# A graph layer with a dense part: the dense tiles begin one step earlier, in a step of their own ahead of block 0

## The chip, the cores and the metric

The kernel runs on one core of a Trainium2 chip. The metric is the device time of one execution in microseconds (us). The engines are named as in the profile: PE is TensorE (PEld its weight loads), DVE is VectorE, ACT is ScalarE, POOL is GpSimd, SP is SyncE, whose only work here is to start transfers.

## The reference, cut to what matters

```python
proj = jnp.einsum('ni,rio->nro', nfeat, relation_weight)      # 50000 nodes, 10 relations, 64 features
t_r, h_r = proj[src, etype], proj[dst, etype]                 # 25000 edges, sorted by dst
att = jnp.sum(t_r * jnp.tanh(h_r + efeat), axis=-1)
a = softmax of att over the edges that share a dst
h_nb = segment_sum(nfeat[src] * a[:, None], dst)
out = leaky_relu((nfeat + h_nb) @ res_fc_w.T) + leaky_relu(nfeat * h_nb @ res_fc2_w.T)
return layernorm(x + out, axis=-1)
```

Most nodes have no edge. For those h_nb is zero and the output is layernorm(x + leaky_relu(x @ res_fc_w.T)): the dense part computes this for all 50000 rows, and the rows that have edges are written over later.

## The kernel before, in words

**Two kinds of work.** The edges lie in 196 columns of 128, put together in 25 blocks of 8 columns (the last has 4). The rows of x lie in 49 dense tiles of 1024 rows. All engines follow one list of steps, s = -1 to 28, each engine with its own instruction order written out by hand. Step s works at block s (relation products), block s-1 (attention), block s-2 (outputs), block s-3 (norm), and at the three dense tiles 3s+3, 3s+4 and 3s+5 (the function `tiles(s)`). So step -1 has dense tiles 0 to 2 and nothing of a block but the transposes that prepare block 0 (`turn_in(0)`, the last thing of PE in that step). Step 15 has the last dense tile, 48.

**A dense tile.** PE transposes it (`dense_turn`, L553), ACT copies it out (L672), PE multiplies (`dense_y`, L560), ACT applies the relu (L677), DVE adds (L974), sums (L979) and centres (L984), ACT squares (L684), DVE sums the squares (L989). For the three tiles of a step together ACT takes roots (`roots`, L730, with a table load for Sqrt ahead of it and one for Exp behind it, L731), DVE the reciprocal (`inverse_roots`, L996), and ACT scales (`dense_norm`, L691, eight pieces a tile). SP stores the tile. The third tile of a step is finished in the step after (it is called DP there). `dred_done`, `sqrt_done`, `rec_done` and `dmul_done` count these.

**Gathers and scatters.** POOL starts 384 gathers of 128 rows each (L441), 16 for a block, and then 196 scatters (L465) in which the blocks' output rows are written over the dense ones, one after another in its own order, with one more gather (L476) and a last scatter (L482) near the end. Ahead of the first scatter POOL waits until all dense tiles have been stored.

**The tie.** POOL is held back by a count of PE's instructions. `pe_marks` walks PE's list and notes at every group of matmuls how many instructions PE has done by its end: 8 for a dense transpose, 16 for a dense product, 16 for each of a block's ten relation products, 256 for a block in all. Gather number n (from 0) waits for the last mark whose count is at most PACE * n - LEAD:

```python
PACE, LEAD, LEAD_OUT = 14.6, 250, 450
need = [k for k, (_, _, work) in enumerate(marks) if work <= min(n * PACE - (LEAD if n < G_MOVES[NS] else LEAD_OUT), step_end)]
if need and need[-1] > at[0]:
    pool.wait_ge(marks[at[0]][0], marks[at[0]][1])
```

**SP's order.** In each step SP starts the loads of a later block's types and edge rows (`load_typ`, `load_e`), the loads of dense tiles to come (`load_x`, each behind the transpose of the tile that had the buffer), and the stores of the dense tiles that are ready (`store_o`, each behind its `dmul_done`). Ahead of the first step it loads the tiles 0 to 3 and 18 short lists of row numbers (L360, L362).

Of the kernel before, what the change touches and what calls it, by code (L numbers as in the profile page):

```python
# [7 lines left out]
AX = mybir.AxisListType  # L8
# [20 lines left out]
RZ = 6  # L29
RO = 3  # L30
RW = 18
PACE, LEAD, LEAD_OUT = 14.6, 250, 450


def wait(eng, sem, value):

    if value > 0:
        eng.wait_ge(sem, value)


def gnn_resnorm(nc, x, src, dst, eattr, etype, relw, resw, resw2, out):
    N, D = x.shape
# [6 lines left out]
    ND = -(-N // DB)  # L49
# [16 lines left out]
    C_BEFORE = [QUAD * n for n in G_BEFORE]  # L66

    def tiles(s):
        return [d for d in range(3 * s + 3, 3 * s + 6) if 0 <= d < ND]

    LAST = NS + 3
    TR_DENSE, TR_PAIR, tr_uses = {}, {}, 0
    for s in range(-1, LAST + 1):
        for d in tiles(s)[0:1]:
            TR_DENSE[d], tr_uses = tr_uses, tr_uses + 1
        if 0 <= s - 2 < NS:
            for g in range(groups(s - 2)):
                TR_PAIR[s - 2, g], tr_uses = tr_uses, tr_uses + 1
        for d in tiles(s)[1:3]:
            TR_DENSE[d], tr_uses = tr_uses, tr_uses + 1  # L80
# [15 lines left out]
    with ExitStack() as ctx:  # L96
# [9 lines left out]
        def sems(name, n):  # L106
# [45 lines left out]
        sqd = sb("sqd", [P, 2, 512])  # L152
# [3 lines left out]
        ssq = sb("ssq", [P, 2, 4, COLS])  # L156
# [46 lines left out]
        zadd_done, zsum_done, zmid_done, dsq_done, dred_done = (  # L203
            sem("zadd_done"), sem("zsum_done"), sem("zmid_done"), sem("dsq_done"), sem("dred_done"))
# [21 lines left out]
        def pe_marks():  # L226

            marks, work, ends = [], [0], {}

            def mark(done, value, instructions):  # L230
                work[0] += instructions
                marks.append((done, value, work[0]))

            for s in range(-1, LAST + 1):
                main, e, f, d = 0 <= s < NS, s - 1, s - 2, tiles(s)
                quarters = 2 * groups(f) if 0 <= f < NS else 0

                def turned(k):
                    if len(d) > k:
                        mark(tr_in, TR_DENSE[d[k]] + 1, 8)  # L240

                def multiplied(k):
                    if len(d) > k:
                        mark(y_done, d[k] + 1, 16)

                def quads(first, last):
                    if main:
                        for r in range(first, last):
                            mark(quad_done, s * R + r + 1, 16)

                def paired(q):
                    if quarters > q:
                        mark(y12_done, Q_BEFORE[f] + q + 1, 8)

                turned(0)
                if main:
                    mark(eadd_done, s + 1, 2 * cols(s))
                if 0 <= e < NS:
                    mark(att_done, e + 1, 2 * cols(e))
                multiplied(0)  # L260
                quads(0, 4)
                if quarters > 0:
                    mark(tr_in, TR_PAIR[f, 0] + 1, 8)
                quads(4, 5)
                if quarters > 2:
                    mark(tr_in, TR_PAIR[f, 1] + 1, 8)
                quads(5, 6)
                paired(0)
                turned(1)
                quads(6, 7)  # L270
                paired(1)
                multiplied(1)
                quads(7, 8)
                paired(2)
                turned(2)
                quads(8, 9)
                paired(3)
                multiplied(2)
                quads(9, 10)
                if 0 <= s + 1 < NS:  # L280
                    mark(xT_done, s + 2, 2 * cols(s + 1))
                ends[s] = work[0]
            return marks, ends
# [4 lines left out]
        def _(sp):  # L288
# [101 lines left out]
            for k in range(len(ROW_BLOCKS)):  # L390
                load_ids(k)

            for s in range(-1, LAST + 1):
                d = 3 * s + 3
                load_typ(s + 1 if s >= 0 else NS)
                load_e(s + 2 if s >= 0 else NS)
                rows_at((s - 1) * PER_STEP)
                for n in tiles(s - 2)[2:3]:
                    store_o(n)
                load_x(d + 4)  # L400
                rows_at((s - 1) * PER_STEP + 1)
                load_x(d + 5)
                rows_at((s - 1) * PER_STEP + 2)
                for n in tiles(s - 1)[0:2]:
                    store_o(n)
                rows_at((s - 1) * PER_STEP + 3)
                load_x(d + 6)
                rows_at((s - 1) * PER_STEP + 4)
                rows_at((s - 1) * PER_STEP + 5)
                if 0 <= s - 1 < NS:  # L410
                    store_hist(s - 1)
# [78 lines left out]
        def _(pe):  # L490
# [90 lines left out]

            pe.wait_ge(typeT_out, 2)
            pe.wait_ge(setup_m, 3)
            for s in range(-1, LAST + 1):
                main, e, f = 0 <= s < NS, s - 1, s - 2
                D0, D1, D2 = (n if n in tiles(s) else None for n in (3 * s + 3, 3 * s + 4, 3 * s + 5))
                quarters = 2 * groups(f) if 0 <= f < NS else 0
                if D0 is not None:
                    dense_turn(D0)
# [71 lines left out]
        def _(act):  # L661
# [22 lines left out]
                act.activation(sqd[:, d % 2, :], zd[:, d % RZ, :], ACT.Square).then_inc(dsq_done, 1)  # L684

            def dense_norm(d):
                s = d // 3
                act.wait_ge(rec_done, s + 1)
                wait(act, o_stored[d % RO], d // RO * DMA)
                for j in range(DR):  # L690
                    ins = act.activation(o_t[:, d % RO, j * D:(j + 1) * D], zd[:, d % RZ, j * D:(j + 1) * D], ACT.Copy,  # L691
                                         scale=rstd[:, s % 2, d % 3, j:j + 1])
                ins.then_inc(dmul_done, 1)
# [30 lines left out]
                         s_ps[:, YQ:YQ + 2 * P].rearrange("p (j k f) -> p j k f", j=2, k=2)).then_inc(pf_done, 1)  # L724

            def roots(s):
                wait(act, dred_done, min(ND, 3 * s + 3))
                wait(act, red2_done, min(NS, s - 3))
                wait(act, rec_done, s - 1)
                act.activation(sd[:, s % 2, :, :], ssq[:, s % 2, :, :], ACT.Sqrt, scale=1.0 / D, bias=eps_t[:, 0:1]).then_inc(sqrt_done, 1)  # L730
                act.activation(fix[:, 15:16], eps_t[:, 0:1], ACT.Exp)  # L731

# [3 lines left out]
                act.activation(sqf[:, 0:cols(f), :], zcf[:, f % 2, 0:cols(f), :], ACT.Square).then_inc(fsq_done, 1)  # L736

            def final_out(f, s):
                act.wait_ge(rec_done, s + 1)
                if f >= RW:  # L740
                    act.wait_ge(scattered[f % RW], sum(cols(n) for n in range(f % RW, f, RW)) * DMA)
                for j in range(cols(f)):
                    ins = act.activation(out_r[:, f % RW, j, :], zcf[:, f % 2, j, :], ACT.Copy, scale=rstd[:, s % 2, 3, j:j + 1])  # L743
                ins.then_inc(fmul_done, 1)

            act.wait_ge(setup_m, 2)
            for s in range(-1, LAST + 1):
                e, f, l, o = s - 1, s - 2, s - 3, s - 4
                D0, D1, D2 = (n if n in tiles(s) else None for n in (3 * s + 3, 3 * s + 4, 3 * s + 5))
                DP = 3 * s + 2 if 3 * s + 2 in tiles(s - 1) else None  # L750
                quarters, done = 2 * groups(f) if 0 <= f < NS else 0, tiles(s - 1)
                if 0 <= e < NS:
                    tanh(e)
# [22 lines left out]
                    weigh(e, 1)  # L776
                if quarters > 2:
                    pair_copy(f, 1)
                if s >= 0:
                    roots(s)  # L780
                if quarters > 0:
                    pair_out(f, 0)
# [45 lines left out]
        def _(v):  # L828
# [157 lines left out]
            def dense_sum(d):  # L986
                v.wait_ge(dsq_done, d + 1)
                wait(v, sqrt_done, d // 3 - 1)
                v.tensor_reduce(ssq[:, d // 3 % 2, d % 3, :], sqd[:, d % 2, :].rearrange("p (j f) -> p j f", f=D), AX.X,  # L989
                                ALU.add).then_inc(dred_done, 1)  # L990

            def inverse_roots(s):
                v.wait_ge(sqrt_done, s + 1)
                wait(v, fmul_done, s - 5)
                wait(v, dmul_done, min(ND, 3 * (s - 1)))
                v.reciprocal(rstd[:, s % 2, :, :], sd[:, s % 2, :, :]).then_inc(rec_done, 1)  # L996

            def pair_sum(f):
# [38 lines left out]
            def final_squares(f):  # L1037
                n = cols(f)
                v.wait_ge(fsq_done, f + 1)
                wait(v, sqrt_done, f + 3)  # L1040
                v.tensor_reduce(ssq[:, f % 2, 3, 0:n], sqf[:, 0:n, :], AX.X, ALU.add).then_inc(red2_done, 1)

            masks_of_ends()
            for s in range(-1, LAST + 1):
                main, e, f, l = 0 <= s < NS, s - 1, s - 2, s - 3
                D0, D1, D2 = (n if n in tiles(s) else None for n in (3 * s + 3, 3 * s + 4, 3 * s + 5))
                DP = 3 * s + 2 if 3 * s + 2 in tiles(s - 1) else None
                on, ending, late = 0 <= e < NS, 0 <= f < NS, 0 <= l < NS
                if DP is not None:
                    dense_total(DP)  # L1050
# [44 lines left out]
                if on:  # L1095
                    sum_one(e, 4)
                    sum_one(e, 5)
                if s >= 0:
                    inverse_roots(s)
                if main:  # L1100
                    mask(s, 8)
# [116 lines left out]
```

## Time and profile before

| what | value |
| --- | --- |
| three runs | 783.05, 784.95 and 785.43 us, median 784.95 us |
| the profiled execution: its own time | 783.19 us |
| the profiled execution: span of its instructions | 781.2 us |
| mean granted TensorE clock over the span | 0.909 of full speed |
| busy: PE, DVE, ACT, POOL | 557.4, 632.8, 500.7 and 598.2 us |

A time in the profile counts from the start of the span. Between the span and the execution's own time lie 2.0 us. Busy time of POOL is that of its instructions alone; the 0.3 us that it takes from one indirect transfer to the next is counted as idle.

### The profile page before, as it was taken

How to read it: one execution, taken by the hardware profiler on the slowest of the kernel's cores; microseconds unless marked ns; L12 is line 12 of the kernel's file. 1: busy time of each engine (PE TensorE's matmuls, PEld its weight loads, DVE VectorE, ACT ScalarE, POOL GpSimd, SP SyncE). 2: the span in 40 equal slices, each digit the busy share in tenths (PEclk: the TensorE clock that was granted, in tenths of full speed). 3: DMA queues.
4: the chain of work that ended last, by engine and by line, in shares of the span. 5: the costliest groups of instructions: out<-in, count | busy, mean ns of one | idle time of the engine just before them, and what ended most of it. 6: DMA issues, size and time to landing. Idle time of an engine off the chain costs nothing. (4 is left out here: it accounts for less than half of the span.)

```text
span 781.2 us, 14663 instructions
## 1 busy us (share of the span) xinstructions
PE 557.4 (71%) x3780; PEld 295.6 (38%) x3780; DVE 632.8 (81%) x1115; ACT 500.7 (64%) x1474; POOL 598.2 (77%) x590
## 2 busy tenths in 40 slices
PE   1898888889889788879878968788878877520000
PEld 1543445445355345445434523334333333310000
DVE  1799999999999999999999998999999997450020
ACT  0367768679778877877977977655666566660040
POOL 6777777777777777777777777777777777777776
PEclk9999999999999999999999999999999999555555
DMA  5452443444443433432542333222222121000000
GB/s 134 112 180 78 121 127 105 130 115 112 120 119 107 135 118 94 141 125 79 148 123 87 107 94 92 64 75 74 72 74 72 34 90 34 24 17 18 18 18 17
DMA packets 49458, 70.41 MB, mean 90 GB/s; under 512 B 17451, under 2 KB 20967, under 8 KB 49375
## 3 DMA queue, kind: packets, MB, share of 16 engines
q1 hardware_dynamic: 30750, 52.33, 20.5%
q0 software_dynamic: 18624, 17.16, 10.5%
q8 instruction: 30, 0.49, 0.3%
q14 instruction: 54, 0.43, 0.2%
HBM read 45.61 MB, written 25.78 MB: 91 GB/s over the span
## 5 line engine op out<-in xcount | busy, mean ns | idle before, releaser
L441 POOL DMA_INDIRECT xsd<-in_x,ends_i x384 | 394.2, 1027 | 117.9 <-issue 108.0
L912 DVE SCALAR_TENSOR_TENSOR xm<-typ,xT_ps 128x1024 f32<-128x1024 f32 (+1 forms) x250 | 293.7, 1184 | 0.3 <-issue 0.3
L543 PE MATMUL t_ps<-xm,w_rel 64*64 64x512 f32 (+1 forms) x1000 | 270.4, 626 | 22.0 <-DVE xm L912 20.0
L545 PE MATMUL h_ps<-xm,w_rel 64*64 64x512 f32 (+1 forms) x1000 | 270.4, 626 | 0.0
L465 POOL DMA_INDIRECT out<-out_r,row_i x196 | 200.8, 1025 | 59.8 <-issue 54.9
L560 PE MATMUL y_ps<-bd_cat,dT 128*128 128x256 f32 x392 | 100.4, 401 | 16.3 <-DVE zd L974 13.4
L691 ACT ACTIVATE o_t<-zd,rstd 128x64 f32<-128x64 f32 x392 | 98.5, 335 | 13.4 <-DVE rstd L996 13.4
L543 PEld LDWEIGHTS t_ps<-xm,w_rel 64*64 64x64 f32 x1000 | 54.6, 136 | 123.8 <-DVE xm L912 86.1
L578 PE MATMUL s_ps<-bd_both,uwT 128*128 128x128 f32 x392 | 72.4, 310 | 39.0 <-issue 38.2
L578 PEld LDWEIGHTS s_ps<-bd_both,uwT 128*128 128x128 f32 x392 | 54.0, 200 | 114.9 <-issue 85.5
L560 PEld LDWEIGHTS y_ps<-bd_cat,dT 128*128 128x128 f32 x392 | 73.6, 198 | 30.3 <-issue 12.5
L954 DVE SCALAR_TENSOR_TENSOR es<-es,wd,wx 128x64 f32<-128x64 f32 x196 | 55.1, 281 | 11.6 <-ACT wx L704 0.6
L568 PE MATMUL tr_ps<-ident,uw 128*128 128x128 f32 x196 | 33.2, 294 | 40.3 <-DVE uw L1007 34.5
L698 ACT ACTIVATE wd<-delta 128x16 f32<-128x16 f32 (+1 forms) x25 | 5.4, 216 | 86.4 <-DVE delta L942 55.8
L545 PEld LDWEIGHTS h_ps<-xm,w_rel 64*64 64x64 f32 x1000 | 54.5, 136 | 0.0
L711 ACT ACTIVATE h_t<-es,rs 128x64 f32<-128x64 f32 x196 | 49.5, 336 | 6.4 <-DVE rs L969 6.4
L723 ACT COPY l<-s_ps 128x256 f32<-128x256 f32 x98 | 35.2, 359 | 27.6 <-PE s_ps L578 27.5
L704 ACT ACTIVATE wx<-xsd,wd 128x64 f32<-128x64 f32 x196 | 52.1, 337 | 0.8
L568 PEld LDWEIGHTS tr_ps<-ident,uw 128*128 128x128 f32 x196 | 21.4, 145 | 79.8 <-DVE uw L1007 55.0
L743 ACT ACTIVATE out_r<-zcf,rstd 128x64 f32<-128x64 f32 x196 | 49.2, 333 | 0.1
L736 ACT ACTIVATE sqf<-zcf 128x512 f32<-128x512 f32 (+1 forms) x25 | 15.6, 623 | 44.2 <-DVE zcf L1034 44.2
L974 DVE TENSOR_TENSOR zd<-rd,y_ps 128x512 f32<-128x512 f32 x49 | 33.2, 677 | 9.2 <-ACT rd L677 9.2
(143 smaller groups left out, 756.4 us busy)
## 6 DMA issues: line engine op xcount, KB each, us to landing
xsd<-in_x SPq DMA_DIRECT2D x1024, 0.2 KB
x_in<-in_x SPq DMA_DIRECT2D x48, 256.0 KB
typ<-typ_d SPq DMA_DIRECT2D x24, 512.0 KB
out<-o_t SPq DMA_DIRECT2D x48, 256.0 KB, 2.1
xsd<-in_x,ends_i POOLq DMA_INDIRECT x384
hist<-es SPq DMA_DIRECT2D x24, 256.0 KB, 2.1
ea<-in_edge_attr SPq DMA_DIRECT2D x24, 224.0 KB
out<-out_r,row_i POOLq DMA_INDIRECT x196, 2.1
```

What stands on the lines that cost most here:

```text
L441: pool.indirect_dma_start(xsd[:, s % RX, j, side, :], None, x[:, :], bass.IndirectOffsetOnAxis(ap=ends_i[:, side, c:c + 1], axis=0),).then ...
L465: pool.indirect_dma_start(out[:, :], bass.IndirectOffsetOnAxis(ap=row_i[:, c:c + 1], axis=0), out_r[:, s % RW, j, :], None, bounds_check=t ...
L543: pe.matmul(t_ps[h * D:(h + 1) * D, 0:n], w_rel[0:D, r, :], xm[0:D, b, h * n:(h + 1) * n], start=(r == 0), stop=(r == R - 1), skip_group_c ...
L545: mm = pe.matmul(h_ps[(1 - h) * D:(2 - h) * D, 0:n], w_rel[D:P, r, :], xm[D:P, b, (1 - h) * n:(2 - h) * n], start=False, stop=(r == R - 1) ...
L560: mm = pe.matmul(y_ps[:, j * 2 * P:(j + 1) * 2 * P], dT[:, d % 2, j * P:(j + 1) * P], bd_cat.rearrange("p k f -> p (k f)"), start=True, st ...
L568: mm = pe.transpose(tr_ps[:, j * P:(j + 1) * P], uw[:, g * QUAD + j, :, :].rearrange("p k f -> p (k f)"), ident[:, :])
L578: mm = pe.matmul(s_ps[:, YQ + j * P:YQ + (j + 1) * P], uwT[:, q // 2, k * P:(k + 1) * P], bd_both[:, :], start=True, stop=True)
L691: ins = act.activation(o_t[:, d % RO, j * D:(j + 1) * D], zd[:, d % RZ, j * D:(j + 1) * D], ACT.Copy, scale=rstd[:, s % 2, d % 3, j:j + 1])
L704: ins = act.activation(wx[:, j, :], xsd[:, e % RX, j, 0, :], ACT.Copy, scale=wd[:, e % 2, 0, j:j + 1])
L711: ins = act.activation(h_t[:, j, :], es[:, f % RS, j, :], ACT.Copy, scale=rs[:, f % 2, j:j + 1])
L912: v.scalar_tensor_tensor(xm[:, (s * R + r) % RM, 0:n], typ[:, s % RT, 0:n], float(r), xT_ps[:, 0:n], ALU.is_equal, ALU.mult).then_inc(mask ...
L954: v.scalar_tensor_tensor(es[:, e % RS, j, :], old, wd[:, e % 2, 1, j:j + 1], wx[:, j, :], ALU.mult, ALU.add).then_inc(chain_done, 1)
```

## The change

The steps begin at s = -2, and the dense tiles of step s are 3s+6, 3s+7 and 3s+8. Step -2 has the tiles 0 to 2, step -1 has 3 to 5, step 0 has 6 to 8, and tile 48 lies in step 14. Block s stays in step s. The roots are taken in step -1 too, and all counts of roots follow: one more `sqrt_done` and `rec_done` by each step. LEAD goes from 250 to 178, that is 72 instructions less, as PE's list has 72 more ahead of block 0.

```diff
-PACE, LEAD, LEAD_OUT = 14.6, 250, 450
+PACE, LEAD, LEAD_OUT = 14.6, 178, 450
...
-        return [d for d in range(3 * s + 3, 3 * s + 6) if 0 <= d < ND]
+        return [d for d in range(3 * s + 6, 3 * s + 9) if 0 <= d < ND]
...
-            for s in range(-1, LAST + 1):
+            for s in range(-2, LAST + 1):
-                d = 3 * s + 3
+                d = 3 * s + 6
                 load_typ(s + 1 if s >= 0 else NS)
                 load_e(s + 2 if s >= 0 else NS)
...
             def dense_norm(d):
-                s = d // 3
-                act.wait_ge(rec_done, s + 1)
+                s = d // 3 - 1
+                act.wait_ge(rec_done, s + 2)
...
             def roots(s):
-                wait(act, dred_done, min(ND, 3 * s + 3))
+                wait(act, dred_done, min(ND, 3 * s + 6))
                 wait(act, red2_done, min(NS, s - 3))
-                wait(act, rec_done, s - 1)
+                wait(act, rec_done, s)
...
-                if s >= 0:
+                if s >= -1:
                     roots(s)
...
             def inverse_roots(s):
-                v.wait_ge(sqrt_done, s + 1)
+                v.wait_ge(sqrt_done, s + 2)
                 wait(v, fmul_done, s - 5)
-                wait(v, dmul_done, min(ND, 3 * (s - 1)))
+                wait(v, dmul_done, min(ND, 3 * s))
...
-                wait(v, sqrt_done, f + 3)
+                wait(v, sqrt_done, f + 4)
...
-                if s >= 0:
+                if s >= -1:
                     inverse_roots(s)
```

The loops of PE, ACT and DVE begin at -2 and name their tiles by the new numbers in the same way; the order inside a step is not changed.

## Rows read from the trace of the kernel before

**Rows 1.** Page, the span in 40 equal slices: busy tenths of POOL.

```profile
POOL 6777777777777777777777777777777777777776
```

**Rows 2.** Waits of POOL: total us, times, longest us.

```profile
POOL xsd L441 <- issue: 108.0, 354, 0.3
...
POOL xsd L441 <- PE h_ps L545: 5.2, 17, 0.3
```

**Rows 3.** Groups by line: busy us, mean ns | idle before and releaser.

```profile
L441 POOL DMA_INDIRECT xsd<-in_x,ends_i x384 | 394.2, 1027 | 117.9 <-issue 108.0 <-PE h_ps L545 5.2 <-PE s_ps L578 1.5
...
L465 POOL DMA_INDIRECT out<-out_r,row_i x196 | 200.8, 1025 | 59.8 <-issue 54.9 <-PE h_ps L545 3.7 <-PE s_ps L578 1.2
```

**Rows 4.** Timeline of POOL: start us, us; gathers 24, 26, 88, 383; the end.

```profile
34.13 0.94 POOL L441 DMA_INDIRECT xsd<-in_x,ends_i  x1 [0.30 <-issue]
...
36.63 0.94 POOL L441 DMA_INDIRECT xsd<-in_x,ends_i  x1 [0.30 <-issue]
...
114.83 1.12 POOL L441 DMA_INDIRECT xsd<-in_x,ends_i  x1 [0.30 <-issue]
...
513.63 0.95 POOL L441 DMA_INDIRECT xsd<-in_x,ends_i  x1 [0.30 <-PE s_ps L578]
...
739.70 0.99 POOL L476 DMA_INDIRECT es_end<-hist,fix_i  x1 [0.30 <-issue]
...
776.80 0.97 POOL L482 DMA_INDIRECT out<-out_fix,fix_i  x1 [0.30 <-issue]
```

**Rows 5.** Timeline of PE: products 0 and 2, turn and product 3, block 3.

```profile
19.15 3.78 PE L560 MATMUL y_ps<-bd_cat,dT 128*128 128x256 f32 x8 [2.02 <-ACT dT L672]
...
27.96 1.97 PE L560 MATMUL y_ps<-bd_cat,dT 128*128 128x256 f32 x8 [1.07 <-DVE zd L974]
...
30.63 0.60 PE L553 MATMUL tr_ps<-ident,x_in 128*128 128x128 f32 x4
...
31.96 1.94 PE L560 MATMUL y_ps<-bd_cat,dT 128*128 128x256 f32 x8
...
111.87 1.06 PE L545 MATMUL h_ps<-xm,w_rel 64*64 64x512 f32 x1
```

**Rows 6.** Timeline of ACT, from the relu of tile 2 on.

```profile
29.96 0.60 ACT L677 ACTIVATE rd<-y_ps 128x512 f32<-128x512 f32 x1
...
31.27 0.59 ACT L672 COPY dT<-tr_ps 128x512 f32<-128x512 f32 x1 [0.19 <-DVE zd L974]
...
34.89 0.63 ACT L684 ACTIVATE sqd<-zd 128x512 f32<-128x512 f32 x1 [0.36 <-DVE zd L984]
35.54 1.28 ACT L730 ACT_TABLE_LOAD   x1
40.01 0.32 ACT L730 ACTIVATE sd<-ssq,eps_t 128x32 f32<-128x32 f32 x1 [3.19 <-DVE ssq L989]
...
41.65 0.20 ACT L731 ACTIVATE fix<-eps_t 128x1 f32<-128x1 f32 x1
...
43.73 2.02 ACT L691 ACTIVATE o_t<-zd,rstd 128x64 f32<-128x64 f32 x8 [1.40 <-DVE rstd L996]
...
49.61 0.60 ACT L677 ACTIVATE rd<-y_ps 128x512 f32<-128x512 f32 x1
```

**Rows 7.** Timeline of DVE: the add of tile 2, and the end.

```profile
30.59 0.69 DVE L974 TENSOR_TENSOR zd<-rd,y_ps 128x512 f32<-128x512 f32 x1
...
742.20 0.28 DVE L1172 SCALAR_TENSOR_TENSOR before<-es_end,fix,xT_ps 128x64 f32<-128x64 f32 x1 [40.64 <-DMA es_end<-hist,fix_i]
```

**Rows 8.** Timeline of SP: loads of tiles 4 to 6.

```profile
33.37 1.30 SPq L305 DMA_DIRECT2D x_in<-in_x  x3
```

**Rows 9.** DMA issues by line: count, KB each, us to landing.

```profile
out<-o_t SPq DMA_DIRECT2D x48, 256.0 KB, 2.1
```

**Rows 10.** Windows: us, busy of PE, PEld, DVE, ACT, POOL, granted clock.

```profile
474.00:478.38 4.38, 2.03 (x19) 1.74 (x22) 4.35 (x9) 3.12 (x13) 3.47 (x4) 1.00 0.17 51
478.38:481.79 3.41, 3.41 (x20) 1.00 (x16) 3.41 (x8) 0.81 (x4) 2.61 (x3) 0.50 0.17 29
```

More of the change, by code:

```diff
@@ L232, in mark @@
                 marks.append((done, value, work[0]))
-            for s in range(-1, LAST + 1):
+            for s in range(-2, LAST + 1):
                 main, e, f, d = 0 <= s < NS, s - 1, s - 2, tiles(s)
@@ L391, in _ @@
                 load_ids(k)
-            for s in range(-1, LAST + 1):
-                d = 3 * s + 3
+            for s in range(-2, LAST + 1):
+                d = 3 * s + 6
                 load_typ(s + 1 if s >= 0 else NS)
@@ L583, in _ @@
             pe.wait_ge(setup_m, 3)
-            for s in range(-1, LAST + 1):
+            for s in range(-2, LAST + 1):
                 main, e, f = 0 <= s < NS, s - 1, s - 2
-                D0, D1, D2 = (n if n in tiles(s) else None for n in (3 * s + 3, 3 * s + 4, 3 * s + 5))
+                D0, D1, D2 = (n if n in tiles(s) else None for n in (3 * s + 6, 3 * s + 7, 3 * s + 8))
                 quarters = 2 * groups(f) if 0 <= f < NS else 0
@@ L738, in final_out @@
             def final_out(f, s):
-                act.wait_ge(rec_done, s + 1)
+                act.wait_ge(rec_done, s + 2)
                 if f >= RW:
@@ L746, in _ @@
             act.wait_ge(setup_m, 2)
-            for s in range(-1, LAST + 1):
+            for s in range(-2, LAST + 1):
                 e, f, l, o = s - 1, s - 2, s - 3, s - 4
-                D0, D1, D2 = (n if n in tiles(s) else None for n in (3 * s + 3, 3 * s + 4, 3 * s + 5))
-                DP = 3 * s + 2 if 3 * s + 2 in tiles(s - 1) else None
+                D0, D1, D2 = (n if n in tiles(s) else None for n in (3 * s + 6, 3 * s + 7, 3 * s + 8))
+                DP = 3 * s + 5 if 3 * s + 5 in tiles(s - 1) else None
                 quarters, done = 2 * groups(f) if 0 <= f < NS else 0, tiles(s - 1)
@@ L988, in dense_sum @@
                 wait(v, sqrt_done, d // 3 - 1)
-                v.tensor_reduce(ssq[:, d // 3 % 2, d % 3, :], sqd[:, d % 2, :].rearrange("p (j f) -> p j f", f=D), AX.X,
+                v.tensor_reduce(ssq[:, (d // 3 - 1) % 2, d % 3, :], sqd[:, d % 2, :].rearrange("p (j f) -> p j f", f=D), AX.X,
                                 ALU.add).then_inc(dred_done, 1)
             def inverse_roots(s):
-                v.wait_ge(sqrt_done, s + 1)
+                v.wait_ge(sqrt_done, s + 2)
                 wait(v, fmul_done, s - 5)
-                wait(v, dmul_done, min(ND, 3 * (s - 1)))
+                wait(v, dmul_done, min(ND, 3 * s))
                 v.reciprocal(rstd[:, s % 2, :, :], sd[:, s % 2, :, :]).then_inc(rec_done, 1)
@@ L1039, in final_squares @@
                 v.wait_ge(fsq_done, f + 1)
-                wait(v, sqrt_done, f + 3)
+                wait(v, sqrt_done, f + 4)
                 v.tensor_reduce(ssq[:, f % 2, 3, 0:n], sqf[:, 0:n, :], AX.X, ALU.add).then_inc(red2_done, 1)
             masks_of_ends()
-            for s in range(-1, LAST + 1):
+            for s in range(-2, LAST + 1):
                 main, e, f, l = 0 <= s < NS, s - 1, s - 2, s - 3
-                D0, D1, D2 = (n if n in tiles(s) else None for n in (3 * s + 3, 3 * s + 4, 3 * s + 5))
-                DP = 3 * s + 2 if 3 * s + 2 in tiles(s - 1) else None
+                D0, D1, D2 = (n if n in tiles(s) else None for n in (3 * s + 6, 3 * s + 7, 3 * s + 8))
+                DP = 3 * s + 5 if 3 * s + 5 in tiles(s - 1) else None
                 on, ending, late = 0 <= e < NS, 0 <= f < NS, 0 <= l < NS
```

## The prediction, made before the changed kernel ran

> **What bounds the kernel now.** I read the page's slices first. POOL has the same digit from the second slice to the last [rows 1], though DVE and PE stop well before the end. A flat 7 over a whole run, on an engine that only starts transfers, means a chain without holes, so I read POOL's waits next. Its idle time is made of pieces of at most 0.3 us, 354 of them for the gathers alone, and the pieces that PE's count released are no longer than the others [rows 2]. So the tie never holds POOL back in this run: each wait was already met when POOL came to it. The groups give the sum: 394.2 + 117.9 for 384 gathers and 200.8 + 59.8 for 196 scatters make 772.7 us of the 781.2 [rows 3], and the last scatter starts at 776.80 [rows 4]. Last, what else could set the end? DVE sits idle 40.64 us until the late gather of POOL, started at 739.70, brings its data [rows 4, 7]; the blocks are done some 38 us before POOL asks for them. POOL's chain sets the end. A saving on PE, ACT or DVE gives nothing; a hole in POOL's chain lengthens the run by its own length.
>
> **What the change does to the tie.** The counts can be worked out from the list. Before, step -1 has three tiles at 24 and the transposes of block 0 at 16, that is 88. Gather 24 may run at 14.6 x 24 - 250 = 100.4, so it waits for count 96, the transpose of tile 3, first mark of step 0. After, two dense steps make 72 + 72 + 16 = 160; gather 24 may run at 14.6 x 24 - 178 = 172.4 and waits for 168, the transpose of tile 6, again the first mark of step 0. Up to step 14 every gather thus keeps its place relative to its block. If block 0 begins later in time, each of these marks comes later by as much, and POOL is free of it only by the slack it has now.
>
> The slack now, as start less the 0.30 us of issue less the end of the matmul it waits for: gather 24, 34.13 - 0.30 - (30.63 + 0.60) = 2.6 us. Gather 26, product of tile 3: 36.63 - 0.30 - 33.90 = 2.4 us. Gather 88, first relation product of block 3: 114.83 - 0.30 - 112.93 = 1.6 us [rows 4, 5]; this is the smallest of all. Later it grows, as a block with dense tiles takes 22.5 gathers. So the stall is the delay of block 0 less about 2.4, at least less 1.6 and at most less 2.6, and it is paid once.
>
> **How late block 0 comes.** Step -2 after is step -1 before, without the transposes: it ends with the relu of tile 2 at 30.56 [rows 6]. Then comes the new step -1, and only behind it `turn_in(0)`. Nothing of a block lies beside it, so its own chain counts. ACT's order in it is copy 3, relu 3, square 2, roots, copy 4, norm 0, square 3, relu 4, copy 5, norm 1, square 4, relu 5. With copies at 0.59, relus at 0.60, squares at 0.63, a norm at 2.02, a table load at 1.28, the root at 0.32, the Exp at 0.20 [rows 6], DVE passes like the add at 0.69 [rows 7], product 1.97 and transpose 0.60 [rows 5]:
>
> - copy 3 to 31.2; product 3 waits for it and for the add of tile 2 (31.28), 31.4 to 33.4; relu 3 to 34.0.
> - DVE has centred tile 2 by 32.7; square 2 to 34.6; DVE sums it by 35.3; the Sqrt table, loaded meanwhile, is in at 35.9; root 36.2, Exp table 37.5, Exp 37.7.
> - copy 4 to 38.3. PE has had only the 0.6 us transpose of tile 4 since 33.4. Tile 4's load is the first of three that SP starts at 33.37 [rows 8], behind the row lists, as now; with 2.1 us to landing as a store of that size has [rows 9], it is in by 36.
> - product 4 from 38.5. At the high clock it takes 1.97; the first product of the run, right after PE had stood mostly still, took 3.78 [rows 5]. I take 3.78: to 42.3. Norm 0 and square 3 lie beside it.
> - relu 4 to 42.9, transpose of tile 5 beside it, copy 5 to 44.0, product 5 from 44.2 to 46.2 beside norm 1 and square 4 (46.6), relu 5 to 47.2.
>
> From relu 2 at 30.56 to relu 5 at 47.2 makes a delay of 16.6 us. What follows (add, sum, first mask of block 0) is the same three steps behind relu 2 now and relu 5 then.
>
> The clock is the choice in this. Before 478.38 PE was busy 2.03 of 4.38 us, and then its granted clock was half, that is 1.2 GHz, for 3.41 us [rows 10]; the gap from 33.4 to 38.5 is emptier. With the high clock throughout the same list gives 14.7, with both products at 3.78 it gives 18.0. The Trainium skill, TensorE: Matmul & The Clock Gate, section What's actually happening, says that a gate sets the array's clock by how busy it has recently been, 1.2 GHz when it was idle; by that rule the first product behind the gap is slow, and the rule speaks against a dense step with nothing beside it. Rows 10 agree; no row shows this very gap.
>
> Bounds for the delay: ACT alone, with no wait in the step, needs 3 x 0.59 + 3 x 0.60 + 3 x 0.63 + 2 x 2.02 + 2 x 1.28 + 0.32 + 0.20 = 12.6 us. The same twelve pieces between block 0's work in step 0 now end at 50.21, 19.65 us behind relu 2 [rows 6]; without masks beside them they can't take longer.
>
> **The parts at no cost, with their cover.**
> - The roots of step -1 are one more set of two table loads, root, Exp and reciprocal; they lie in the chain above.
> - SP in step -1 now has two stores behind norms 0 and 1 and the loads of tiles 7 to 9 ahead of the types and edge rows of the next blocks. These go out near 46 instead of 34.7. Block 1's first mask needs them one block later, some 20 us; if they came after that, the excess would add to the delay.
> - Blocks 0 to 15 carry three tiles fewer in all: 3 x 4 x 0.69 = 8.3 us off DVE, after step 14. The blocks end near 16.6 - 8.3 = 8 us later, POOL asks some 14 later; the 38 us of room stay. Nothing is gained.
> - From step 15 on the counts are as before, so gathers there wait 72 instructions later. A late gather such as 383 starts at 513.63; its old mark, a quarter of block 14's outputs, comes over 20 us earlier, and 72 of a dense-free block's 256 instructions in some 24 us are 7 us. No wait; with less slack than that it would cost the lack.
> - The stores ahead of the first scatter come one block earlier in the list, 12 us earlier in time.
>
> **The sum.** 16.6 - 2.4 = 14.2 us of stall on 783.19 is 797.4. The median of the runs lies 1.8 above the profiled execution, so I forecast the middle, 798. Ends: 12.6 - 2.6 = 10.0 gives 793.2; 19.65 - 1.6 = 18.1 gives 801.2, and 803.0 on the median.
>
> **Rivals.**
> - *High clock in the whole step.* 14.7 - 2.4 = 12.3, 795.5. It holds if the gap doesn't lower the clock. Chance 0.15.
> - *Step -1 as long as the same pieces take now.* If the loads of tiles 4 and 5 land late, or both products are slow (18.0), up to 18.1: 799 to 803. Chance 0.15.
> - *No change.* The tie moves with the block and POOL is not stalled, if block 0 comes less than 1.6 + 2.4 us (0.3%) late. For it: the slack is real, and PE and DVE are half idle ahead of block 0. Against it: ACT's own 12.6 us follow relu 2 in order. Chance 0.06, near 784.
> - *Faster.* POOL's gathers take 1.027 us in the mean, the short ones 0.94 [rows 3, 4]: 384 x 0.087 + 196 x 0.055 is some 44 us of lengthening, the scatters against 0.97. It comes beside the blocks' work, so a POOL that stands otherwise to the blocks could lose some of it. It decides once more than 14.2 + 2.4 of the 44 vanish; at 25, the run takes 772. Against it: the blocks' work beside POOL is the same, and POOL already drifts through all positions to it. Chance 0.05.
>
> **How the numbers follow.** The forecast as it stands has the remaining 0.59. All cases but the last two are slower. About 0.3% (2.4 us) is what a measurement of this kernel can tell from no change. Faster 0.05, same 0.06, slower 0.89. The range takes in both ends of the delay, with 2 us below for lengthening that vanishes and 1 above for the spread of runs: 791 to 804.
>
> **What the profile after would show.** POOL: holes behind marks of PE between gathers 14 and 24, about 12 us by gather 24 and little more to gather 88, none later; the first scatter and the last each some 14 us later. PE: the transposes of block 0 end near 47 instead of 30.8; product 4 at 3.78. DVE's last wait for the late gather is still over 40 us. The prediction is wrong if POOL has no hole over 1 us, if block 0 begins before 43, or if holes come late, at the scatters.

## The result and the profile after

The changed kernel takes 796.92 us in the median of 9 runs (795.38 to 800.77), the kernel before 784.02 us in 10 runs beside them (782.05 to 786.06). The ratio is 1.0171, 95% interval 1.0151 to 1.0191: slower by 12 to 15 us. The profiled execution took 797.38 us with a span of 795.7 us, 14.5 us more than the span before.

The place to look is POOL. The first fence is the waits of POOL in the changed kernel (total us, times, longest us); it answers to [rows 2].

```profile
POOL xsd L441 <- issue: 107.0, 351, 0.3
...
POOL xsd L441 <- PE tr_ps L553: 10.0, 5, 4.8
POOL xsd L441 <- PE y_ps L560: 7.8, 6, 2.1
POOL xsd L441 <- PE h_ps L545: 4.9, 16, 0.3
```

Before, no wait for PE was longer than the 0.3 us of issue. Now POOL waits for dense transposes (L553) and dense products (L560), up to 4.8 us at once; the waits for relation products (L545) are still plain issue time. The groups of the page for the gathers and scatters, as in [rows 3]:

```profile
L441 POOL DMA_INDIRECT xsd<-in_x,ends_i x384 | 394.8, 1028 | 132.5 <-issue 107.0
...
L465 POOL DMA_INDIRECT out<-out_r,row_i x196 | 200.2, 1021 | 59.8 <-issue 57.3
```

The transfers themselves cost what they did: 394.8 + 200.2 = 595.0 us now, 394.2 + 200.8 = 595.0 us then. Only the gathers' idle time grew, from 117.9 to 132.5. The timeline of POOL shows each hole: gathers 14, 16, 18 to 21, 23, 24 and 26, then the first scatter and the last. It answers to [rows 4].

```profile
22.77 0.95 POOL L441 DMA_INDIRECT xsd<-in_x,ends_i  x1 [1.65 <-PE y_ps L560]
...
26.24 0.94 POOL L441 DMA_INDIRECT xsd<-in_x,ends_i  x1 [1.27 <-PE y_ps L560]
...
30.14 0.95 POOL L441 DMA_INDIRECT xsd<-in_x,ends_i  x1 [1.71 <-PE tr_ps L553]
33.17 0.94 POOL L441 DMA_INDIRECT xsd<-in_x,ends_i  x1 [2.08 <-PE y_ps L560]
36.86 0.94 POOL L441 DMA_INDIRECT xsd<-in_x,ends_i  x1 [2.75 <-PE tr_ps L553]
42.64 0.94 POOL L441 DMA_INDIRECT xsd<-in_x,ends_i  x1 [4.83 <-PE tr_ps L553]
...
47.09 0.94 POOL L441 DMA_INDIRECT xsd<-in_x,ends_i  x1 [1.96 <-PE y_ps L560]
48.41 0.94 POOL L441 DMA_INDIRECT xsd<-in_x,ends_i  x1 [0.38 <-PE tr_ps L553]
...
51.08 0.94 POOL L441 DMA_INDIRECT xsd<-in_x,ends_i  x1 [0.47 <-PE y_ps L560]
...
530.00 1.00 POOL L465 DMA_INDIRECT out<-out_r,row_i  x1 [0.30 <-issue]
...
791.23 0.97 POOL L482 DMA_INDIRECT out<-out_fix,fix_i  x1 [0.31 <-issue]
```

Each hole less 0.30 us of issue, added up, is 14.2 us by gather 24 and 14.4 us by gather 26. After that none is over 0.02 us. The last scatter stands 791.23 - 776.80 = 14.4 us later: the holes of the first 51 us reach the end undiminished.

Why the marks are late is seen on PE in step -1 (timeline, as [rows 5]) and on ACT (as [rows 6]).

```profile
35.94 0.66 PE L553 MATMUL tr_ps<-ident,x_in 128*128 128x128 f32 x4 [3.03 <-DMA x_in<-in_x]
37.73 3.78 PE L560 MATMUL y_ps<-bd_cat,dT 128*128 128x256 f32 x8 [1.14 <-ACT dT L672]
41.30 1.06 PE L553 MATMUL tr_ps<-ident,x_in 128*128 128x128 f32 x4
43.04 3.78 PE L560 MATMUL y_ps<-bd_cat,dT 128*128 128x256 f32 x8 [0.68 <-ACT dT L672]
46.61 1.09 PE L511 MATMUL xT_ps<-ident,xsd 128*128 128x128 f32 x8
47.54 0.60 PE L553 MATMUL tr_ps<-ident,x_in 128*128 128x128 f32 x4
```

```profile
29.47 0.60 ACT L677 ACTIVATE rd<-y_ps 128x512 f32<-128x512 f32 x1
...
35.37 0.32 ACT L730 ACTIVATE sd<-ssq,eps_t 128x32 f32<-128x32 f32 x1
...
37.11 0.57 ACT L672 COPY dT<-tr_ps 128x512 f32<-128x512 f32 x1
...
41.55 0.60 ACT L677 ACTIVATE rd<-y_ps 128x512 f32<-128x512 f32 x1 [1.44 <-PE y_ps L560]
...
46.85 0.60 ACT L677 ACTIVATE rd<-y_ps 128x512 f32<-128x512 f32 x1 [1.44 <-PE y_ps L560]
```

From the end of the relu of tile 2 (30.07) to that of tile 5 (47.45) step -1 takes 17.4 us. Products 4 and 5 take 3.78 us each, nearly twice the 1.97 of product 2 in [rows 5]. The windows (columns as in [rows 10]) show the granted clock: half, that is 1.2 GHz, from 36.48 to 46.72, behind 5.58 us in which PE was busy 2.51. Those begin with product 3; behind it PE stood for 3.03 us until tile 4 had come.

```profile
30.90:36.48 5.58, 2.51 (x12) 1.85 (x12) 3.66 (x7) 3.50 (x5) 1.13 (x2) 1.00 0.45 133
36.48:46.72 10.24, 8.43 (x22) 6.24 (x22) 3.76 (x6) 7.23 (x23) 3.13 (x3) 0.50 0.38 122
```

The blocks are still not what sets the end. DVE's timeline, as in [rows 7], shows it idle longer than before while it waits for POOL's late gather:

```profile
756.27 0.28 DVE L1172 SCALAR_TENSOR_TENSOR before<-es_end,fix,xT_ps 128x64 f32<-128x64 f32 x1 [44.43 <-DMA es_end<-hist,fix_i]
```

### The profile page after: what moved, and what is told of

Read it like the earlier page. It is cut to its first block and busy times, and to the rows that moved or that the text cites. A ratio compares the mean times of both kernels' runs of the same rounds, so it can differ in the third digit from the quotient of the medians.

```text
span 795.7 us, 14669 instructions
## 1 busy us (share of the span) xinstructions
PE 561.6 (71%) x3780; PEld 299.8 (38%) x3780; DVE 633.4 (80%) x1116; ACT 504.4 (63%) x1478; POOL 598.1 (75%) x590
## 5 line engine op out<-in xcount | busy, mean ns | idle before, releaser
L441 POOL DMA_INDIRECT xsd<-in_x,ends_i x384 | 394.8, 1028 | 132.5 <-issue 107.0
L545 PE MATMUL h_ps<-xm,w_rel 64*64 64x512 f32 (+1 forms) x1000 | 269.4, 626 | 0.0
L465 POOL DMA_INDIRECT out<-out_r,row_i x196 | 200.2, 1021 | 59.8 <-issue 57.3
L560 PE MATMUL y_ps<-bd_cat,dT 128*128 128x256 f32 x392 | 105.1, 416 | 18.5 <-DVE zd L974 14.5
L560 PEld LDWEIGHTS y_ps<-bd_cat,dT 128*128 128x128 f32 x392 | 76.6, 206 | 34.1 <-ACT dT L672 12.6
L545 PEld LDWEIGHTS h_ps<-xm,w_rel 64*64 64x64 f32 x1000 | 54.9, 136 | 0.0
```

Of the source, the lines that this page charges most:

```text
L441: pool.indirect_dma_start(xsd[:, s % RX, j, side, :], None, x[:, :], bass.IndirectOffsetOnAxis(ap=ends_i[:, side, c:c + 1], axis=0),).then ...
L465: pool.indirect_dma_start(out[:, :], bass.IndirectOffsetOnAxis(ap=row_i[:, c:c + 1], axis=0), out_r[:, s % RW, j, :], None, bounds_check=t ...
L545: mm = pe.matmul(h_ps[(1 - h) * D:(2 - h) * D, 0:n], w_rel[D:P, r, :], xm[D:P, b, (1 - h) * n:(2 - h) * n], start=False, stop=(r == R - 1) ...
L560: mm = pe.matmul(y_ps[:, j * 2 * P:(j + 1) * 2 * P], dT[:, d % 2, j * P:(j + 1) * P], bd_cat.rearrange("p k f -> p (k f)"), start=True, st ...
```

## The experiments

The theory: the tie holds POOL back until the late block 0 comes, and nothing else costs time. Rival A: the late blocks lengthen the run by themselves. Rival B: the smaller LEAD is the cost, the dense step is free.

### The changed kernel with the old lead

```diff
-PACE, LEAD, LEAD_OUT = 14.6, 178, 450
+PACE, LEAD, LEAD_OUT = 14.6, 250, 450
```

> The changed kernel with the old LEAD of 250. Theory (the tie holds POOL back until the late block 0 comes): holes remain, but fewer gathers wait ahead of step -1's last product; from the mark ends of the changed kernel's trace, three holes at gathers 25, 26 and 27, 9.3 us in all, so 791.8 us. Rival A (the late blocks themselves lengthen the run, whatever POOL waits for): 797. Rival B (the smaller LEAD is the cost, the dense step costs nothing): 784.

Measured: 791.05 us (790.04 to 792.52), ratio to before 1.0090 (1.0068 to 1.0112). The timeline of POOL shows the three holes:

```profile
38.30 0.95 POOL L441 DMA_INDIRECT xsd<-in_x,ends_i  x1 [3.32 <-PE tr_ps L553]
43.62 0.95 POOL L441 DMA_INDIRECT xsd<-in_x,ends_i  x1 [4.37 <-PE tr_ps L553]
46.29 0.95 POOL L441 DMA_INDIRECT xsd<-in_x,ends_i  x1 [1.72 <-PE y_ps L560]
```

They are gathers 25, 26 and 27 with 3.0, 4.1 and 1.4 us beyond the issue, 8.5 us in all, where 9.3 was expected. The missing 0.8 us is product 5: in this run the half clock ended between the two products (PE's timeline and a window).

```profile
38.71 3.78 PE L560 MATMUL y_ps<-bd_cat,dT 128*128 128x256 f32 x8 [0.68 <-ACT dT L672]
...
44.02 1.99 PE L560 MATMUL y_ps<-bd_cat,dT 128*128 128x256 f32 x8 [0.68 <-ACT dT L672]
```

```profile
36.75:43.58 6.83, 5.75 (x16) 4.13 (x16) 1.25 (x4) 4.95 (x14) 0.95 (x1) 0.50 0.53 183
```

Product 5, the mark of gather 27, ends at 46.01 here and at 46.82 in the changed kernel. Neither 784 nor 797 fits: the lead sets how much of step -1's lateness reaches POOL, and both A and B alone are out.

### The changed kernel with a lead of 400

```diff
-PACE, LEAD, LEAD_OUT = 14.6, 178, 450
+PACE, LEAD, LEAD_OUT = 14.6, 400, 450
```

> The changed kernel with LEAD 400, so that no gather has to wait for step -1. Theory: no hole in POOL's chain, 782 to 784 us, although block 0 still begins some 17 us later than before. Rival A (late blocks lengthen the run): 797. Rival B (the smaller LEAD is the cost): 784, so this run tells A from the theory.

Measured: 782.66 us (781.25 to 784.24), ratio 0.9979 (0.9969 to 0.9989). POOL's longest wait for PE is issue time again (waits of POOL, then ACT and DVE from the timeline):

```profile
POOL xsd L441 <- PE h_ps L545: 1.8, 6, 0.3
```

```profile
47.40 0.60 ACT L677 ACTIVATE rd<-y_ps 128x512 f32<-128x512 f32 x1 [1.43 <-PE y_ps L560]
```

```profile
742.43 0.28 DVE L1172 SCALAR_TENSOR_TENSOR before<-es_end,fix,xT_ps 128x64 f32<-128x64 f32 x1 [27.98 <-DMA es_end<-hist,fix_i]
```

The relu of tile 5 ends at 48.00, so block 0 is as late as in the changed kernel; the room at the end shrinks from 40.64 to 27.98 us, and the run isn't longer. Rival A is out: late blocks cost nothing as long as POOL doesn't wait for them.

### The kernel before with the new lead alone

```diff
-PACE, LEAD, LEAD_OUT = 14.6, 250, 450
+PACE, LEAD, LEAD_OUT = 14.6, 178, 450
```

> The kernel before with LEAD 178 alone; the dense tiles stay where they were. Theory (slack of 1.6 to 2.6 us, then every microsecond is paid): from the mark ends of the trace of before, holes at gathers 14 to 19 of 4.2 us and near 82 of 0.9 us, 5.1 us in all, so 789.1 us. Rival A: 784, as no block is late. Rival B (LEAD is the whole cost): 797.

Measured: 788.42 us (788.01 to 791.39), ratio 1.0064 (1.0043 to 1.0084). The last of its holes of any size (timeline of POOL) and the clock beside it (windows):

```profile
112.53 0.94 POOL L441 DMA_INDIRECT xsd<-in_x,ends_i  x1 [1.45 <-PE y_ps L560]
```

```profile
108.40:111.80 3.40, 3.01 (x7) 2.51 (x8) 3.37 (x6) 1.26 (x6) 2.07 (x3) 0.50 0.11 22
```

Holes at gathers 14 to 21 make 4.4 us, and one at gather 82 another 1.15, 5.6 in all where 5.1 was expected. The product that gather 82 waits for, the first dense one of step 3, lies in a stretch in which the clock was granted at half. The lead alone costs 4.2 us in the median (3.4 to 6.6 by the interval), not 13: rival B is out as the whole cause. It also shows how little slack the kernel before had.

### The low clock in the new step

Thirty transposes of the unit matrix, whose result nothing reads, fill PE's gaps in step -1: 16 behind product 3, 8 behind the transpose of tile 4, 6 behind that of tile 5.

```diff
+            def keep_warm(n):
+                for _ in range(n):
+                    pe.transpose(xT_ps[:, 0:P], ident[:, :], ident[:, :])
...
                     dense_y(D0)
+                if s == -1:
+                    keep_warm(16)
...
                     dense_turn(D1)
+                if s == -1:
+                    keep_warm(8)
...
                     dense_turn(D2)
+                if s == -1:
+                    keep_warm(6)
```

> The changed kernel with 30 transposes of the unit matrix put between the dense products of step -1, into a tile that nothing reads; they compute nothing that is used. Theory (products 4 and 5 at the low clock make the delay 17.4 us): the clock stays high, both products take 1.97 us, the relu of tile 5 ends near 44.2 and the stall falls from 14.4 to 11.2 us, 793.7 us. If the clock isn't what makes them slow, or if ACT's order sets the step's length alone: no less than 796.

Measured: 795.75 us (794.60 to 797.82), ratio 1.0152 (1.0127 to 1.0177). The timelines of PE and POOL and two windows (behind the new lines, ACT's and DVE's line numbers in this kernel are ten higher):

```profile
38.21 1.99 PE L560 MATMUL y_ps<-bd_cat,dT 128*128 128x256 f32 x8
...
41.95 1.97 PE L560 MATMUL y_ps<-bd_cat,dT 128*128 128x256 f32 x8 [0.65 <-DVE zd L984]
```

```profile
126.25 0.94 POOL L441 DMA_INDIRECT xsd<-in_x,ends_i  x1 [1.45 <-PE y_ps L560]
```

```profile
30.00:46.00 16.00, 12.74 (x87) 11.08 (x85) 10.03 (x17) 13.08 (x34) 6.17 (x7) 1.00 0.46 141
122.10:125.50 3.40, 2.99 (x7) 2.46 (x8) 3.37 (x6) 1.28 (x6) 2.09 (x3) 0.51 0.18 37
```

The clock stays high in step -1, both products take 2 us, and the holes of the start fall from 14.4 to 11.65 us: of the 3.2 us expected 2.8 came. Then one more hole of 1.15 us appears at gather 87, which waits for the first dense product of step 3. That product met half clock in the changed kernel too (3.58 us there, 3.47 here). But POOL came to the gather 4.1 us earlier here (free at 124.80, there at 128.90), and the product ended only 3.0 us earlier (125.98, there 128.94). The total is 12.8 us of holes. The time expected was missed by 2 us: in the runs the kernel is only 1.2 us under the changed one, with intervals that overlap. The low clock as the cause of the slow products is shown by the profile; the gain in time of the whole run isn't settled by these runs.

### Controls

The kernel before with a lead of 400:

```diff
-PACE, LEAD, LEAD_OUT = 14.6, 250, 450
+PACE, LEAD, LEAD_OUT = 14.6, 400, 450
```

> The kernel before with LEAD 400 alone, control for the changed kernel with LEAD 400 (0.9979 of before). Theory: no gather waited before, so a longer lead has nothing to take away: POOL's chain keeps its length, 784 us, within 0.2% of before. If instead the looser tie is what made that kernel 0.2% shorter, this one is as short: 782.5.

Measured: 785.89 us (784.38 to 787.16), ratio 1.0008 (0.9999 to 1.0017). No hole, and nothing gained.

The changed kernel with a lead of 400 once more, the edit as above:

> The changed kernel with LEAD 400 once more, on the same chip as its control. Theory: no holes, 782 to 784 us. If the 0.2% is the earlier dense part's own, this one is shorter than the control by 0.2%; if it is the looser tie's, both are; if it is chance, both stand at 784.

Measured: 783.83 us (782.84 to 785.55), ratio 0.9986 (0.9977 to 0.9995). The 0.1 to 0.2% go with the earlier dense part, not with the looser tie. They are below what I had called measurable; which of POOL's transfers give it wasn't settled, as the sums of their durations differ by more than that from one profiled execution to another.

The changed kernel with a lead of 400 and the thirty transposes, both edits as above:

> The changed kernel with LEAD 400 and the 30 transposes whose result is not used, so that block 0 begins some 3 us earlier than with LEAD 400 alone. Theory (POOL's chain alone sets the end): the same time as with LEAD 400, 782 to 784 us. If the start of the blocks counted by itself: 3 us less.

Measured: 784.06 us (783.03 to 785.43), ratio 0.9989 (0.9980 to 0.9998). ACT's timeline shows the relu of tile 5 (L687 here) end at 44.2 instead of 48.0:

```profile
43.61 0.60 ACT L687 ACTIVATE rd<-y_ps 128x512 f32<-128x512 f32 x1
```

Blocks that begin 3.8 us earlier change nothing once POOL doesn't wait: 784.06 against 783.83.

## Why the prediction was right, and where it missed

*What bounds the kernel.* Right. POOL's chain has no hole before, 14.4 us of holes after, and its end moved by 14.4. DVE's wait for the late gather was forecast at over 40 us and is 44.43.

*The tie keeps each gather's place.* Right. Gather 24 waited for the transpose of tile 6, as the counts said.

*The slack.* Right in kind, but not fixed from one trace to the next. At gather 24 it was used up as worked out. At gather 88 I took 1.6 us as the smallest slack of all. With marks 16.9 us later and 14.4 us of holes some 0.9 us more was due there, and no hole came. Half clock lies there in both traces, from 109.74 us before and from 125.22 us now, and meets the product that gather 87 waits for. Before (timelines of PE and POOL, and a window):

```profile
108.48 2.53 PE L560 MATMUL y_ps<-bd_cat,dT 128*128 128x256 f32 x8 [0.83 <-DVE zd L974]
...
113.58 0.94 POOL L441 DMA_INDIRECT xsd<-in_x,ends_i  x1 [0.30 <-issue]
```

```profile
109.74:113.15 3.41, 3.41 (x16) 1.27 (x18) 3.41 (x6) 0.60 (x1) 2.72 (x3) 0.50 0.14 29
```

Now (the same):

```profile
125.36 3.58 PE L560 MATMUL y_ps<-bd_cat,dT 128*128 128x256 f32 x8 [0.83 <-DVE zd L974]
...
129.22 0.94 POOL L441 DMA_INDIRECT xsd<-in_x,ends_i  x1 [0.32 <-PE y_ps L560]
```

```profile
125.22:128.64 3.42, 3.27 (x8) 2.52 (x8) 3.38 (x5) 1.01 (x5) 2.58 (x3) 0.50 0.14 28
```

The product's end moved by 17.9 us (111.01 to 128.94), and the slack of gather 87 was 2.3 us, so 15.7 us was due by then. No hole shows because POOL had lost the difference itself: from gather 26 to 87 it took 78.14 us without a hole, 76.95 before, as its gathers there took longer. The wait was met with nothing to spare, which is luck; with the thirty transposes the same product made a hole of 1.15 us. So the holes were all but complete by gather 24, where I had 12 us there and a little more by gather 88.

*How late block 0 comes.* The chain was right piece by piece up to product 4: copy 4 ended at 37.7 (38.3 forecast, with a start 0.5 us earlier), product 4 took 3.78, tile 4's load was in by 36. The step that missed is the clock behind it: "I take 3.78" for product 4 alone and 1.97 for product 5. The granted clock stayed at half to 46.72, through both, so the term for product 5 was 1.8 us too small. The delay was 17.4 us, between my 16.6 and the 18.0 that I had given for two slow products: the other pieces, which I had added end to end, overlap a little in the trace (copy 3 starts at 29.97, the relu ahead of it ends at 30.07) and came out some 1.0 us shorter. That the one error takes back more than half of the other is luck. Nor is the slow product 5 certain in this step: with LEAD at 250 it took 1.99 us, as forecast. What decides it isn't shown.

*The parts at no cost.* Right: with LEAD at 400 the roots, the stores ahead of the type loads and the late blocks are all still there, and the time is that of before. The type loads went out at 45.97 ("near 46"). The blocks ended 10 us later, where I had some 8; it costs nothing.

*The sum.* Forecast 14.2 us of stall, 14.4 came. The delay was 0.7 us longer, but step -1 began 0.5 us earlier, so the transpose of tile 6 ended 16.9 us after that of tile 3 before (48.14 and 31.23); less the slack of 2.4 to 2.6 that is 14.3 to 14.5. On the runs the kernel is 12.9 us slower, as the profiled execution of before lies under its median and that of after above it. 798 was forecast, 796.92 measured; the 1.8 us that I added for the median came from three runs, and ten make it 0.8. In all four kernels with holes the median rose by 1.3 to 1.7 us less than the holes add up to (12.9 for 14.4, 6.8 for 8.5, 4.2 for 5.6, 11.5 for 12.8). The earlier dense part without holes ran 1.1 to 1.6 us shorter than the kernel before, which would account for three of them, but not for the kernel before with LEAD 178. Each sum of holes lies within the interval of its run, and this stays open.

*The rivals.* "No change" is out by the holes. "Faster" needed the lengthening of POOL's transfers to fall; it stayed (595.0 us of gathers and scatters in both traces). The high clock throughout is what the thirty transposes made, not what the change did by itself. The rival of a longer step -1 had its condition: both products were slow. Its time, 799 to 803, didn't come, as the delay with both slow was 17.4 and not 18.0. The time alone doesn't tell the cases apart, as 12.3 us of stall with the same 1.8 on it is 797.3; the trace does.

## What to carry to other kernels

When one engine's queue runs without holes from end to end, price a change only by the holes that it makes there, and read the slack of each of its waits first. A throttle tied to another engine's progress hands on every delay of that progress once its slack is used: moving work ahead of the first mark needs a longer lead by the time of that work, not by its count of instructions. Here 72 instructions less of lead kept the place of each gather and cost 12.9 us; a lead of 400 made the same dense order cost nothing. And a slack read from one trace can move by more than a microsecond: that of gather 87 went from 2.3 us to none, and no hole came there only because POOL's own transfers had taken 1.2 us longer.

## What the runs showed of the hardware that was not expected

In step -1 of the changed kernel the clock stayed at half for 10.24 us with PE busy 8.43 of them, at the slow rate, behind a stretch busy 2.51 of 5.58 us. In the same step of the run with LEAD 250 it stayed there for 6.83 us. And a stretch of half clock, 3.41 us long in most traces, meets the first dense product of step 3 in all nine: it took 2.53 us before, 3.58 in the changed kernel and 3.18 to 3.75 in the experiments, where product 2 at the high clock took 1.97. A wait that POOL has on it can cost over a microsecond: 1.15 us at gather 82 of one kernel and at gather 87 of another.
